# Latents taken from the normalised keys, with more row buffers and a reordered set-up, in a fused macaron block on Trainium2

### What does this kernel compute?

```python
x = x + 0.5 * (layernorm(x) @ sign(W).T)
n = layernorm(x)
latent = n @ W_basis.T                       # [T, 64], both queries and keys
v = n @ W_v.T + b_v                          # 16 heads of 64
s = where(causal, latent @ latent.T / 8, -inf)
x = x + (softmax(s) @ v) @ W_o.T + b_o       # the same weights for every head
x = x + 0.5 * (layernorm(x) @ sign(W).T)
```

### Which lines change?

The latents are formed from the transposed normalised rows `xc` (the keys), in a transpose of their own (`X`), with the basis alone in `wg` (2 x 64 columns instead of 4 x 64). The signed basis (`G`) and its eight transposes go. `LAT` moves from behind `F1` to between the two row groups' projections. The statistics are taken by halves, each after its half of the FFN's result. The row buffers `xr` go from 7 to 8, the score slots from 5 to 4, and `esum` from two buffers to one. In the set-up, staging slots go from 9 to 5, `e_sb` holds the high half of W_v, and the later parts of the weights' product (`M`) are put between other steps; its last two halves come behind the first block's scores. The `low` and `high` steps of `F1` and `F2` are moved in the lists of VectorE and ScalarE.

```diff
-XR = 7
+XR = 8
 def long_(j):
-    return nk(j) >= 6 or j == 0
+    return nk(j) >= 6
 def next_rows(i):
-    return () if i == 0 else (2 * i + 2, 2 * i + 3)
+    return (2 * i + 2, 2 * i + 3) if i + 1 < NBLK else ()
-SLOTS = (0, 2, 4, 5, 6, 8)
+SLOTS = (0, 2, 4, 6, 8)
...
             def latents(g):
                 key = ("LAT", g)
-                n = TR[("F1", g)]
+                n = TR[("X", g)]
                 acc_free(e, key)
+                wait_transposed(e, n)
                 for ic in range(NCH):
-                    e.matmul(accp(key)[:, 0:256], tht(n, 0)[:, ic * 128:(ic + 1) * 128],
-                             wg[:, ic * 256:(ic + 1) * 256], start=(ic == 0), stop=False)
+                    e.matmul(accp(key)[:, 0:2 * R], tht(n, 0)[:, ic * 128:(ic + 1) * 128],
+                             wg[:, ic * 2 * R:(ic + 1) * 2 * R], start=(ic == 0), stop=False)
                 for ic in range(NCH):
-                    ins = e.matmul(accp(key)[:, 0:128], tht(n, 1)[:, ic * 128:(ic + 1) * 128],
-                                   wg[:, ic * 256:ic * 256 + 128], start=False, stop=(ic == NCH - 1))
+                    ins = e.matmul(accp(key)[:, 0:R], tht(n, 1)[:, ic * 128:(ic + 1) * 128],
+                                   wg[:, ic * 2 * R:ic * 2 * R + R], start=False,
+                                   stop=(ic == NCH - 1))
                 ins.then_inc(s_acc, 1)
...
             product_first()
-            for ct in range(4, 6):
-                for h in range(2):
-                    product_half(ct, h)
+            product_half(4, 0)
+            bias_row()
+            product_half(4, 1)
+            e.wait_ge(d_id, 16)
+            basis()
+            product_half(5, 0)
+            for g in range(2):
+                ffn_half("F1", g, 0)
+                ffn_half("F1", g, 1)
+            product_half(5, 1)
             product_half(6, 0)
             product_half(6, 1)
-            e.wait_ge(d_id, 16)
-            basis()
-            product_half(7, 0)
-            product_half(7, 1)
-            bias_row()
-            ffn_half("F1", 0, 0)
-            ffn_half("F1", 0, 1)
-            ffn_half("F1", 1, 0)
-            ffn_half("F1", 1, 1)
-            basis_signed()
+            e.wait_ge(s_out, ACC[("WB",)] + 1)
             latents(0)
             latents(1)
             ffn_half("F1", 2, 0)
-            ffn_half("F1", 2, 1)
-            latents(2)
...
-            ffn_half("F1", 3, 0)
+            ffn_half("F1", 2, 1)
             bound_all(0)
             scores(0, 0)
+            product_half(7, 0)
+            product_half(7, 1)
+            ffn_half("F1", 3, 0)
             ffn_half("F1", 3, 1)
-            latents(3)
             for i in range(NBLK + 1):
                 if i < NBLK:
                     for c in range(NCH):
                         attend(i, c)
-                if i + 1 < NBLK:
+                if 1 <= i < NBLK - 1:
                     for g in next_rows(i):
                         ffn_half("F1", g, 0)
                         ffn_half("F1", g, 1)
-                        latents(g)
                 if i < NBLK:
                     weight_sums(i)
                     project(2 * i, 0)
                     project(2 * i, 1)
+                for g in next_rows(i):
+                    latents(g)
+                if i < NBLK:
+                    project(2 * i + 1, 0)
                 if i + 1 < NBLK:
                     bound_rows(i + 1)
                     latents_transposed(i + 1)
                 if i < NBLK:
-                    project(2 * i + 1, 0)
+                    project(2 * i + 1, 1)
                 if i + 1 < NBLK:
                     bound_all(i + 1)
                     scores(i + 1, 0)
-                if i < NBLK:
-                    project(2 * i + 1, 1)
...
+            def first_ffn(g):
+
+                for h in range(2):
+                    ffn_out("F1", g, h)
+                    stats(1, g, h)
+
+            def keys(g):
+                keys_low(g)
                 recip(1, g)
+
+            def latents(g):
                 latents_scaled(g)
                 latents_low(g)
-                keys_low(g)
...
             for i in range(NBLK + 1):
...
+                if 1 <= i < NBLK - 1:
+                    first_ffn(2 * i + 2)
+                    keys(2 * i + 2)
+                    low(("F2", 2 * i - 1))
+                    first_ffn(2 * i + 3)
+                    keys(2 * i + 3)
...
+                if i + 2 < NBLK and not long_(i + 1):
+                    rows_stats(0, 2 * i + 5)
                 if i >= 1:
                     ffn_out("F2", 2 * i - 1, 0)
+                if i + 2 < NBLK and not long_(i + 1):
+                    low(("F1", 2 * i + 5))
...
             for i in range(NBLK + 1):
-                if 1 <= i < NBLK - 1:
-                    transpose(("F1", 2 * i + 3))
+                if i + 1 < NBLK:
+                    transpose(("X", 2 * i + 2))
                 if i >= 1:
                     transpose(("F2", 2 * i - 2))
+                if i + 1 < NBLK:
+                    transpose(("X", 2 * i + 3))
+                if i >= 1:
                     transpose(("F2", 2 * i - 1))
                 if i + 2 < NBLK:
                     transpose(("F1", 2 * i + 4))
...
+                if i + 2 < NBLK:
+                    transpose(("F1", 2 * i + 5))
```

More of the change, by code:

```diff
@@ L57, in order_tables @@
 def order_tables():
[L58 to L65, removed]
+    tr = [("F1", 0), ("F1", 1), ("X", 0), ("X", 1), ("F1", 2), ("F1", 3)]
+    acc = [("M", 4, 0), ("BV", 0), ("BV", 1), ("M", 4, 1), ("WB",), ("M", 5, 0)]
+    acc += [("F1", g, h) for g in range(2) for h in range(2)]
+    acc += [("M", 5, 1), ("M", 6, 0), ("M", 6, 1), ("LAT", 0), ("LAT", 1)]
+    acc += [("F1", 2, 0), ("F1", 2, 1), ("M", 7, 0), ("M", 7, 1), ("F1", 3, 0), ("F1", 3, 1)]
+    att = [("LT", 0), ("CT", 0), ("CB", 0), ("S", 0, 0)]
     for i in range(NBLK + 1):
@@ L92 @@
 TR, ACC, ATT, TR_LIST, ATT_LIST = order_tables()
+NAT_LIST = [k for k in TR_LIST if k[0] != "X"]
+NAT = {k: n for n, k in enumerate(NAT_LIST)}
 def last_of_tr(n):
     kind, g = TR_LIST[n]
-    return ACC[("LAT", g)] if kind == "F1" else ACC[("F2", g, 1)]
+    return ACC[("LAT", g)] if kind == "X" else ACC[(kind, g, 1)]
 def build_program():
@@ L165, in build_program @@
         d_y = [sem(f"d_y{k}") for k in range(XR)]
-        d_st = [sem(f"d_st{k}") for k in range(9)]
+        d_st = [sem(f"d_st{k}") for k in range(5)]
         d_id = sem("d_id")
@@ L275, in build_program @@
                xr[:, 4 * C:5 * C], xr[:, 5 * C:6 * C], xr[:, 6 * C:7 * C]]
-        stg += [e_sb[:, 2 * C * k:2 * C * (k + 1)].bitcast(F32) for k in range(4)]
-        slot_of = [w % 9 for w in range(24)]
+        slot_of = [w % 5 for w in range(24)]
         turn_of = [slot_of[:w].count(slot_of[w]) for w in range(24)]
@@ L443, in basis @@
                 ins.then_inc(s_acc, 1)
[L445 to L460, removed]
             def product_first():
@@ L819, in dve_program @@
                               accp(("BV", h))[:, 0:512]).then_inc(s_out, 1)
-            ffn_out("F1", 0, 0)
-            ffn_out("F1", 0, 1)
-            ffn_out("F1", 1, 0)
-            centre(0, 3)
-            ffn_out("F1", 1, 1)
-            low(("F1", 3))
-            for q in range(2):
-                u = ACC[("G", q)]
-                gp = accp(("G", q))[:, :].rearrange("p (cc a r) -> p cc a r", cc=4, a=2)
-                gw = wg4[:, 4 * q:4 * q + 4, :, :]
-                g32 = e32[:, q * 512:q * 512 + 256].rearrange("p (cc r) -> p cc r", cc=4)
-                e.wait_ge(s_gu, q + 1)
-                e.tensor_add(g32, gp[:, :, 0, :], g32).then_inc(s_out, 1)
-                e.wait_ge(s_out, u + 1)
-                e.tensor_copy(gw[:, :, 1, :], g32).then_inc(s_g, 1)
-                e.wait_ge(s_g, 2 * q + 1)
-                e.tensor_sub(gw[:, :, 3, :], g32, gw[:, :, 1, :]).then_inc(s_g, 1)
-            first_norm_tail(0)
-            first_norm_tail(1)
+            rows_stats(0, 1)
+            low(("F1", 1))
+            product_low(4, 1)
+            wg3 = wg[:, :].rearrange("p (ic a r) -> p ic a r", ic=NCH, a=2)
+            wbp = accp(("WB",))[:, :].rearrange("p (ic r) -> p ic r", ic=NCH)
+            e.wait_ge(s_wbh, 1)
+            e.tensor_sub(wg3[:, :, 1, :], wbp, wg3[:, :, 0, :]).then_inc(s_out, 1)
+            rows_stats(0, 2)
+            product_low(5, 0)
+            low(("F1", 2))
+            first_ffn(0)
+            keys(0)
+            first_ffn(1)
+            keys(1)
+            product_low(5, 1)
+            rows_stats(0, 3)
+            product_low(6, 0)
+            low(("F1", 3))
+            product_low(6, 1)
+            latents(0)
+            latents(1)
             running_norm(0)
             bound_max(0)
-            ffn_out("F1", 2, 0)
-            ffn_out("F1", 2, 1)
+            first_ffn(2)
             bound_bias(0)
+            keys(2)
+            product_low(7, 0)
+            product_low(7, 1)
```

(177 more changed lines are left out.)

183 lines of the change are left out of this document (77 added, 106 removed).

### What did one profiled run look like?

How to read it: one execution, slowest core, us unless ns; L and a number is a source line. 1 busy time by engine, 2 the same in 40 slices (tenths; PEclk the granted TensorE clock), 3 DMA queues, 4 the chain that set the end, 5 groups by cost and what they waited for, 6 DMA issues and landing times.

```text
span 2678.1 us, 45179 instructions; the slowest of 8 cores (2667.6 to 2678.1 us)
## 1 busy us (share of the span) xinstructions
PE 2617.1 (98%) x16524; PEld 1548.3 (58%) x16524; DVE 1315.3 (49%) x2805; ACT 723.0 (27%) x1406; POOL 361.5 (13%) x329
## 2 busy tenths in 40 slices
PE   8979999999999999999999999999999999999998
PEld 3545556665745566557655555666574556655763
DVE  6455554445355554554355555444535555455332
ACT  4222222223222222332222222322322222233120
POOL 0011111112001111221101111111200111022110
PEclk9989999999999999999999999999999999999999
DMA  7402212212122222122122222221212222212102
GB/s 228 85 9 64 59 45 56 56 43 45 40 70 65 59 60 56 48 41 47 48 56 64 65 63 48 48 56 48 43 37 72 64 64 56 56 48 47 34 17 63
DMA packets 297307, 152.21 MB, mean 57 GB/s; under 512 B 277313, under 2 KB 277569, under 8 KB 297090
## 3 DMA queue, kind: packets, MB, share of 16 engines
q1 hardware_dynamic: 296576, 148.92, 23.3%
q10 hardware_dynamic: 514, 0.40, 0.1%
HBM read 46.54 MB, written 33.55 MB: 30 GB/s over the span
## 4 chain that ended last, share of the span: by engine, by line
PE 95%; DMA 2%; DVE 2%; ACT 1%; issue 1%; DVEq 0%; ACTq 0%; SPq 0%
PE acc L337 32%; PE att L408 27%; PE acc L431 25%; PE att L393 2%; PE att L391 2%; PE acc L347 2%; PE acc L481 2%; DMA th<-nat 1%; PE acc L350 1%; PE acc L469 1%; PE att L469 1%; PE att L418 0%; PE att L362 0%; DVE nat L614 0%; PE att L371 0%
## 5 line engine op out<-in xcount | busy, mean ns | idle before, releaser
L337 PE MATMUL acc<-swt,th 128*128 128x512 bf16 x4096 | 914.2, 382 | 20.7 <-DMA th<-nat 20.7
L408 PE MATMUL att<-e_sb,xc 128*128 128x256 bf16 (+1 forms) x6912 | 722.1, 267 | 19.3 <-DVE zt L739 15.4
L408 PEld LDWEIGHTS att<-e_sb,xc 128*128 128x128 bf16 x6912 | 648.2, 98 | 97.9 <-issue 20.2
L337 PEld LDWEIGHTS acc<-swt,th 128*128 128x128 bf16 x4096 | 395.1, 98 | 488.2 <-issue 32.9
L431 PE MATMUL acc<-mh,zt 128*128 128x512 bf16 x2048 | 624.6, 379 | 1.5 <-DVE zt L739 1.5
L431 PE MATMUL acc<-ml,zt 128*128 128x512 bf16 x1024 | 388.0, 379 | 0.0
L1157 POOL TENSOR_TENSOR xr<-xr,bvc 128x1024 f32<-128x1024 f32 x64 | 178.1, 2784 | 1471.4 <-DVE xc L669 1471.4
L739 DVE TENSOR_TENSOR zt<-att,zt 128x256 bf16<-128x256 f32 x256 | 106.8, 424 | 542.6 <-ACT zt L984 542.2
L431 PEld LDWEIGHTS acc<-mh,zt 128*128 128x128 bf16 x2048 | 202.7, 99 | 235.6 <-issue 1.6
L625 DVE SCALAR_TENSOR_TENSOR xr<-acc,rs,xr 128x512 f32<-128x512 f32 x256 | 188.9, 749 | 262.2 <-PE acc L337 252.4
L984 ACT ACTIVATE zt<-att 128x256 bf16<-128x256 f32 x256 | 95.7, 382 | 780.1 <-PE att L408 779.5
(11 more groups left out here) (107 smaller groups left out, 1382.2 us busy)
## 6 DMA issues: line engine op xcount, KB each, us to landing
xr<-x_in SPq DMA_DIRECT2D x64, 512.0 KB, 3.6
y_out<-xr SPq DMA_DIRECT2D x64, 512.0 KB, 2.7
th<-nat SPq DMA_TRANSPOSE x128, 4.4
xr<-wo_t SPq DMA_DIRECT2D x3, 512.0 KB, 11.4
xr<-wv_n SPq DMA_DIRECT2D x3, 512.0 KB, 8.0
e_sb<-wv_n SPq DMA_DIRECT2D x3, 512.0 KB, 13.0
e_sb<-wo_t SPq DMA_DIRECT2D x3, 512.0 KB, 13.7
e_sb<-w_t SPq DMA_DIRECT2D x3, 512.0 KB, 5.8
```

The lines of the kernel that those rows point to most:

```text
L337: ins = e.matmul(accp(key)[:, 0:512], tht(n, lo)[:, ic * 128:(ic + 1) * 128], swt[:, ic * C + h * 512:ic * C + (h + 1) * 512], start=(lo = ...
L408: ins = e.matmul(attp(key)[:, o:W], xct(base + k, xl)[:, c * 128:(c + 1) * 128], ek(k, el, o), start=(k == 0 and i == 0), stop=(k == nk(j) ...
```

### How long did it take before?

| | before |
|---|---|
| three timed runs | 2678.89, 3132.55, 3140.78 us |
| the profiled execution: its time | 2679.67 us |
| the profiled execution: its span | 2678.1 us |
| spans of the 8 cores in it | 2667.6 to 2678.1 us |
| granted TensorE clock, mean of each core | 0.992 to 0.995 |
| PE busy | 2617.1 us (98%) |
| chain of waits, share of PE | 95% |
| VectorE (DVE), ScalarE (ACT), GpSimd (POOL) busy | 1315.3, 723.0, 361.5 us |
| DMA queue of the rows and transposes | 148.92 MB, 23.3% of 16 engines' span |

### What did the forecast say?

TensorE, busy 2617 of 2678 us, was taken as the bound, so work leaving its queue and waits that go were summed: 34 + 20 + 10 - 4, about 60 us off 2680 us, giving 2620 us, range 2600 to 2655 us.

### Faster or slower?

Faster: a run takes 2.7% less time than it did.

| | before | after |
|---|---|---|
| median of the timed runs that are compared | 2678.9 us | 2604.4 us |
| ratio, with its 95% interval | | 0.9725 [0.9712, 0.9739] |
| profiled execution: its time | 2679.67 us | 2603.67 us |
| spans of the 8 cores in it | 2667.6 to 2678.1 us | 2598.4 to 2602.1 us |
| granted TensorE clock, mean of each core | 0.992 to 0.995 | 0.995 to 0.997 |

The kernel became 2.75% faster, some 74 us. One of the four runs after the change and two of the four before it are left out, since the cores of a die had a much lower clock in them.

The account below looks back on a forecast made before the run.

Parts of the forecast that it names:

- the sum: Whole kernel: 34 us latents + 20 set-up + 10 FFN waits - 4 new small waits, about 60 us off 2680 us.
- The latents' term: TensorE's latents matmuls, halved in columns: 0.42 to 0.64 us saved on each of 64 groups, 27 to 41 us.
- Seven waits of the first FFN on its transpose in the short blocks: TensorE in short blocks: 13.9 us of waits in all, most ended by the earlier `low`; counted as 10 us.
- The set-up: Signed basis and its wait go, about 6 us; first-block waits are filled by held-back product or lose their cause: 18-21 us.
- New small waits: Waits the change would newly add, put at 4 us against the gain.
- The 6.8 us wait near the end: First FFN's transpose wait near the end: stays, since the same stores stand ahead of that transpose.
- The keys' transpose just hides: Later group of a block: added transpose's chain, 9 to 9.5 us from FFN's end, should just hide behind TensorE's other work.
- the strongest way to the other side: Transposes queue behind one another; chain misses by 2 us in each of 31 blocks, taking 62 us back: kernel stays 2680 us.

### Why was the prediction right in direction and short by a fifth?

The prediction was 2620 us, 60 us off, from a range of 2600 to 2655 us; the kernel took 2604 us, 74 us off. The step that failed is the sum. Two of its terms were short by about 15 us together: the narrower latents, put at 34 us, gave 41 us, and TensorE's clock, put at nothing without a reason, gave about 8 us. The mechanisms that it named were at work, but one of the two causes that it gave for the set-up's gain did little, and it took its terms for separate ones, while the moved latents made the late waits dearer.

The main cause of the gain is the narrower latents. Each group's 16 matmuls, 8 of 256 and 8 of 128 columns before, have 128 and 64 columns, and took 0.68 us of TensorE in place of 1.32 us, on 64 groups. With the changed kernel's matmuls made as wide as before and all else kept, the ratio to the kernel before went from 0.9725 to 0.9875: 40 of the 74 us. The second cause is that in the short blocks, those with 2 or 4 key groups, the centred row of the second group is formed early. With that step alone put back the ratio was 0.9834, 29 us lost. With both put back it was 0.9992 [0.9969, 1.0015], so given all the rest of the change these two carry the gain. That does not make the set-up worth nothing: in that last kernel the waits for the late row are longer than in the kernel before, 3.1 and not 2.0 us each, with a low clock behind all seven of them and not three, and together with 5.2 us of new waits in the second block this takes back what the set-up gave.

- **The latents' term, 34 us: mis-sized.** It was the middle between 27 us, if a 64-column matmul is held to the pace of its weight load, and 41 us, if it costs half of a 128-column one. Eight 64-column matmuls took 0.24 us, 30 ns each, and the term was 41 us. The Trainium skill, "TensorE: Matmul & The Clock Gate", section "Wait — 56ns, not 53.3ns?", gives start-to-start as the columns over 2.4 GHz and about 2.5 ns, with a floor of about 25 ns; worked out for 64 columns that is an estimate of 29 ns. The trace agrees, with 30 ns.
- **Seven waits of the first FFN on its transpose in the short blocks, 10 us: the right mechanism, mis-sized.** The traces had 13.9 us of such waits before and none after. Their worth in the new order is 29 us, for two reasons that the prediction lacked: the latents no longer stand between the two FFN groups, so late waits are 3.1 and not 2.0 us, 21.7 us in all, and behind five of the seven on the slowest core the clock falls.
- **The clock: a term left out.** On the slowest core of before the sum from the traces is 41 us for the latents, 3.7 us for the signed basis and 56.8 - 33.0 = 23.8 us of waits, 68.5 us, against 76.3 us measured. The rest, 8 us, goes with the mean granted clock, from 0.992 to 0.996 on that core: the clock was low for 42.4 us of its span before and for 21.9 us after, and three of the seven late waits of before were followed by 32 matmuls that took 8.6 us, start to start, in place of 6.9 us. On another core, with 0.994 and 0.995, the span fell by 65.5 us.
- **The set-up, 18 to 21 us: right in size, wrong in one cause.** The first block's waits fell from 15.6 to 3.2 us, and the signed basis with its wait gave 6 us, 18 us in all. But the prediction had the held-back quarter of the weights' product fill the waits, or their cause go. With that product put ahead of the latents the wait grew only by 1.6 us and the kernel took 0.9732 of before against 0.9725, within the intervals, so the first of the two does little. The second is what the traces show: before, VectorE came to the first block's attended rows 11 us after they were there, since the tails of groups 2 and 3 stood ahead of them in its list; after, it came 0.3 us after.
- **New small waits, 4 us: about right.** The second block now waits 5.2 us. The 6.8 us wait near the end stayed, as it was foretold.
- **The keys' transpose just hides: right, with a chain that was a little longer.** The chain was put at 9 to 9.5 us from the end of the FFN, against about 11 us of other work. It is 10.2 us against 11.4 us, since VectorE comes to the result's last half 1 us late. It has about 1 us to spare and costs TensorE at most 0.8 us in all on any core, so the strongest way to the other side, 2 us in each of 31 blocks, did not come.

What stays open: no run put the whole set-up back, nor VectorE's order there alone. The first projection starts 25.8 us earlier in the changed kernel, of which 2.6 us is work that moved behind it, and how much of the rest reaches the end is known only together with the other parts.

### What carries over to other kernels?

Where TensorE is 98% busy, count its columns first: here 0.64 us in each of 64 groups was over half of the gain, at the price of 64 more DMA transposes, which were hidden because their chain of 10.2 us was shorter than the 11.4 us of work put between. Before work is moved or shrunk, ask which late arrival it covers: narrower latents alone, in the old order, made each of the seven late waits behind them 0.6 us longer, and gave 30 and not 41 us, the lower clock being another part of that loss. A list step moved early may rest on a buffer that makes its load early: with seven row buffers in place of eight the changed kernel lost 28 us (11 to 46 us).

### What did the runs show of the hardware that I had not expected?

- A short wait could cost 1.3 to 1.7 us more afterwards, and twice that in a few cases. Behind a wait of 3.09 us the 32 matmuls of an FFN group took 8.38 us, and behind 3.11 us 8.67 us, where they took 7.07 us behind 1.90 us; the mean granted clock over 20 us was 0.91 in the first two cases and 1.00 in the last. But the length of the wait does not settle it. Each core has seven such waits, 56 on the chip: in the kernel before, where they are 1.7 to 2.1 us long, 12 of 56 were followed by slow matmuls; with the latents narrow in the order of before (2.4 to 2.7 us) 34 were; with the centred row late in the changed kernel (3.0 to 3.1 us) 26; and with wide latents as well (also 3.0 to 3.1 us) 53. What decides it no run here shows. Since the slowest core sets the time, the unlucky core pays: with the same seven waits one core lost 21.3 us and another 30.7 us, and the cores' spans lay 10.5 us apart before the change, when the waits were there, and 3.7 us after it.
- Matmuls of 64 columns, each with its own weights of 128 columns, ran at 30 ns from start to start. The weight load beside each is listed with 98 ns, and did not hold them back.
